# Attention in a layer of two batches and sixteen heads: the value product of a key block made in two parts of 256 query columns, around the second score product

**Profile.** How to read it: one execution, slowest core, us unless ns; L and a number is a source line. 1 busy time by engine, 2 the same in 40 slices (tenths; PEclk the granted TensorE clock), 3 DMA queues, 4 the chain that set the end, 5 groups by cost and what they waited for, 6 DMA issues and landing times.

```text
span 1390.5 us, 23058 instructions
## 1 busy us (share of the span) xinstructions
PE 1205.7 (87%) x7776; PEld 371.6 (27%) x7776; DVE 643.7 (46%) x1148; ACT 1151.5 (83%) x1390; POOL 124.7 (9%) x140
## 2 busy tenths in 40 slices
PE   0897589999989999989999899999899999987795
PEld 0443222222211222212222112222122222445563
DVE  5663234433333344434333333444333333498988
ACT  3563269999998999989999989999999999557472
POOL 3232120000000000000000000000000002130113
PEclk9999899999999999999999999999999999989997
DMA  5122210000010100000000101000000000000003
GB/s 176 46 74 69 82 40 24 24 24 24 24 32 19 33 29 29 24 24 23 23 24 23 30 20 34 29 28 24 24 23 24 23 23 1 1 1 1 0 16 106
DMA packets 31186, 45.08 MB, mean 32 GB/s; under 512 B 4663, under 2 KB 22967, under 8 KB 31095
## 3 DMA queue, kind: packets, MB, share of 16 engines
q1 hardware_dynamic: 31095, 43.73, 10.6%
HBM read 31.00 MB, written 12.58 MB: 31 GB/s over the span
## 4 chain that ended last, share of the span: by engine, by line
ACT 34%; issue 29%; PE 19%; DVE 12%; ACTq 2%; SPq 2%; DMA 1%; POOL 1%; DVEq 0%; POOLq 0%
ACT work L533 31%; PE ps L1244 6%; PE ps L1233 4%; PE ps L1132 3%; PE ps L1125 3%; DVE stats L653 3%; DVE work L1018 1%; PE ps L1252 1%; DVE v_sb L979 1%; DVE y_sb L979 1%; ACTq L530 1%; DMA k_parts<-parts 1%; DVE y_sb L697 1%; PE ps L1118 1%; PE ps L1152 1%
## 5 line engine op out<-in xcount | busy, mean ns | idle before, releaser
L533 ACT ACTIVATE work<-ps 128x1024 f32<-128x1024 f32 x1024 | 973.8, 1021 | 54.2 <-PE ps L1233 44.9
L1244 PE MATMUL ps<-work,v_head 128*32 128x512 f32 x4096 | 552.7, 612 | 0.5 <-ACT work L533 0.5
L1233 PE MATMUL ps<-q_three,k_three 64*128 64x512 f16 x2048 | 400.2, 389 | 72.7 <-ACT work L533 40.9
L790 DVE TENSOR_REDUCE group_max<-ps 128x2 f32<-128x1024 f32 x248 | 303.8, 1225 | 204.1 <-PE ps L1182 204.1
L1233 PEld LDWEIGHTS ps<-q_three,k_three 64*128 64x128 f16 x2048 | 97.9, 92 | 651.1 <-ACT work L533 602.0
L889 DVE COPY square<-ps 128x512 f32<-128x512 f32 x32 | 22.1, 691 | 308.9 <-PE ps L1244 308.9
L1244 PEld LDWEIGHTS ps<-work,v_head 128*32 128x32 f32 x4096 | 80.9, 108 | 131.7 <-issue 126.9
L318 POOL TENSOR_TENSOR v_head<-v_sb,one_col 128x256 f32<-128x256 f32 x32 | 19.6, 612 | 929.2 <-PE ps L1244 929.2
L1182 PE MATMUL ps<-group_sums,q_three 48*128 48x512 f16 x496 | 95.0, 380 | 0.0
L1118 PE MATMUL ps<-ident_sb,token 128*128 128x128 f32 x192 | 29.1, 301 | 53.5 <-DVE token L751 38.1
L441 ACT ACTIVATE square<-work 120x512 f32<-120x512 f32 x32 | 20.1, 628 | 54.9 <-DVE work L759 54.8
(11 more groups left out here) (148 smaller groups left out, 834.1 us busy)
## 6 DMA issues: line engine op xcount, KB each, us to landing
k_three<-k_parts SPq DMA_DIRECT2D x64, 128.0 KB
q_three<-q_parts SPq DMA_DIRECT2D x64, 128.0 KB
x_sb<-in_x SPq DMA_DIRECT2D x8, 512.0 KB, 8.6
k_three<-k_parts SPq DMA_DIRECT2D x64, 64.0 KB
out<-y_sb SPq DMA_DIRECT2D x8, 512.0 KB, 2.9
q_parts<-parts SPq DMA_DIRECT2D x16, 240.0 KB, 2.4
k_parts<-parts SPq DMA_DIRECT2D x16, 240.0 KB, 2.4
k_three<-k_parts SPq DMA_DIRECT2D x64, 60.0 KB
```

What stands on the lines that cost most here:

```text
L533: nc.scalar.activation(probs[:, kb % 4, :].rearrange("p (f a q) -> p f a q", f=2, a=2)[:, :, half, :], ps[:, half * 2:half * 2 + 2, :], AC ...
L790: nc.vector.tensor_reduce(group_max[:, m % 2, :, pair], ps[:, 4:6, :], AX_X, ALU.max).then_inc(s_gmax, 1)
L1233: last = nc.tensor.matmul(ps[:, half * 2 + n, :], kT[m % 3][rows, kb * P:(kb + 1) * P], qT[m % 3][rows, half * CT:(half + 1) * CT], start= ...
L1244: last = nc.tensor.matmul(ps[c * VW:(c + 1) * VW, 6 + m % 2, :], v_head[:, m % 2, kb, :], probs[:, kb % 4, c * CT:(c + 1) * CT], start=(kb ...
```

**Timings so far.**

| | before |
|---|---|
| time, median of 3 runs | 1393.35 us (1393.21 to 1393.75) |
| profiled execution: its own time / its span | 1392.25 us / 1390.5 us |
| TensorE matmul busy | 1205.7 us (87%), 7776 instructions |
| TensorE weight load busy | 371.6 us (27%), 7776 instructions |
| ScalarE busy | 1151.5 us (83%) |
| VectorE busy | 643.7 us (46%) |
| exponentials (L533) | 1024, 973.8 us busy |
| value products (L1244) | 4096, 552.7 us busy |
| score products (L1233) | 2048, 400.2 us busy |

**Reference program.**

```python
x = x + _layernorm(attn(_layernorm(x)))      # x: 2 x 2048 x 256, float32
x = x + _layernorm(ffn(_layernorm(x)))
...
# in attn, h = 16 heads of dh = 16:
q = proj_h(v @ Wq.T); k = proj_h(v @ Wk.T)
vv = transpose((v @ Wv.T).reshape(B, T, h, dh))
sc = (-einsum(q[..., :1], k[..., :1]) + einsum(q[..., 1:], k[..., 1:])) / dh ** 0.5
at = softmax(sc, axis=-1)
out = einsum('bhqk,bhkc->bhqc', at, vv)
```

**Change tried.** For `kb > 0`, the value product of a block is issued as two parts, of the first 256 and the last 256 columns of each chunk of 512 queries. Part 0 stands where the value product stood; part 1 stands behind the score product of half 0 of the next block. Block 0 stays whole, at part 0's place. The semaphore `s_pv` is still raised once for a block, behind its last matmul.

```diff
-            def weigh(g, m, kb):
-
-                pe.wait_ge(s_exp, g * (2 * KB) + (kb * 2 + 2))
-                if kb == 0:
+            def weigh(g, m, kb, part):
+
+                if part == 0:
+                    pe.wait_ge(s_exp, g * (2 * KB) + (kb * 2 + 2))
+                if kb == 0 and part == 0:
                     pe.wait_ge(s_vhead, g + 1)
+                if kb == 0 and part == 1:
+                    return
+                cols = slice(0, CT) if kb == 0 else slice(part * CT // 2, (part + 1) * CT // 2)
 
                 for c in range(QC):
-                    last = nc.tensor.matmul(ps[c * VW:(c + 1) * VW, 6 + m % 2, :], v_head[:, m % 2, kb, :],
-                                            probs[:, kb % 4, c * CT:(c + 1) * CT], start=(kb == 0), stop=(kb == KB - 1))
-                last.then_inc(s_pv, 1)
+                    last = nc.tensor.matmul(ps[c * VW:(c + 1) * VW, 6 + m % 2, cols], v_head[:, m % 2, kb, :],
+                                            probs[:, kb % 4, c * CT:(c + 1) * CT][:, cols], start=(kb == 0),
+                                            stop=(kb == KB - 1 and part == 1))
+                if kb == 0 or part == 1:
+                    last.then_inc(s_pv, 1)
...
                     scores(g, m, kb, 1)
                     if kb > 0:
-                        weigh(g, m, kb - 1)
+                        weigh(g, m, kb - 1, 0)
                     elif not first:
-                        weigh(g - 1, m - 1, KB - 1)
+                        weigh(g - 1, m - 1, KB - 1, 0)
                     if kb + 1 < KB:
                         scores(g, m, kb + 1, 0)
                     elif not last:
                         scores(g + 1, m + 1, 0, 0)
+                    if kb > 0:
+                        weigh(g, m, kb - 1, 1)
+                    elif not first:
+                        weigh(g - 1, m - 1, KB - 1, 1)
                     if kb == 1 and not first:
                         turn_out(g - 1, m - 1)
...
-            weigh(HEADS - 1, 1, KB - 1)
+            for part in range(2):
+                weigh(HEADS - 1, 1, KB - 1, part)
```

**After the run.** Run time went up by 0.84%.

| | before | after |
|---|---|---|
| median of the unprofiled runs | 1393.28 us (1392.39 to 1393.75, 4 runs) | 1404.45 us (1403.79 to 1406.78, 4 runs) |
| ratio after / before | | 1.0084, 95% interval 1.0066 to 1.0101 |
| profiled execution: its span | 1390.5 us | 1402.0 us |
| TensorE matmul busy | 1205.7 us | 1263.5 us |
| ScalarE busy | 1151.5 us | 1163.4 us |

The kernel became 11.2 us slower. The page of the changed kernel first: the total, the busy times, the queue that brings the instructions, and two lines of the costliest groups.

What follows compares the result with a forecast made beforehand. It took ScalarE as the bound, TensorE close behind with 0.14 us slack. 15 us from pair-product blocks plus 2 us behind long gaps made about 17 us, less 2 us for rounding: 1408 us, between 1394 and 1426 us.

Steps and rivals of the forecast that it cites:

- The largest term of the sum: Steps with a pair product, 0.07 us over ScalarE's pace: seven blocks in 31 heads, 15 us.
- ScalarE sets the pace: Where the change acts, ScalarE bounds a head of about 31.0 us, at 0.96 us an exponential; TensorE close behind.
- The earlier score products: Score products come half a value product earlier; claimed worth nothing where ScalarE already runs without gaps.
- A step with a pair product: Seven key blocks a head: TensorE needs about 1.99 us after the split, against ScalarE's 1.92 us.
- its extra of 0.21 us for TensorE: Per block: 0.09 us second passage to values, about as much back, 0.03 us for the second set of weight loads.
- The passage from scores to values: On TensorE, a second one in each block costs about 0.09 us: 0.32 less 0.23 us.
- The slow stretch behind each long gap: Behind TensorE's longer gap once per six heads: perhaps 0.5 us more, five times, 2 us.
- a loss of 15 us: Blocks with a pair product exceed ScalarE's pace by 0.07 us, in seven blocks of 31 heads.

**Why the prediction hit the number and missed the cause.**

The predicted time was 1408 us, and 1404.45 us was measured. The largest term of the sum was wrong all the same.

The main cause of the 11.2 us is the place of TensorE's loop in its program. The split put 224 more instructions ahead of the loop, which begins at instruction 1481 in place of 1257. From there TensorE starts each new pass with a score product and one of the eight instructions of a value product, and then stops a second time at each of the four ways back (the jump from the end of a pass of the loop to the next), for 1.9 to 2.6 us, 9.1 us in all. Eight small matmuls at the start of the changed kernel, which move the loop's head 31 instructions on, took the second stop away and brought the time to 1389.49 us, 0.9988 of the kernel before. Fifty-six of them in the kernel before, its value products whole, brought second stops of 1.5 to 2.4 us, 7.5 us in all, and 1404.22 us, 1.0085 of the kernel before; the change itself measured 1.0084. Together the two runs show that the place does it, not the number of instructions in the loop. The time follows the stops with something on top: the loss at the ways back was 11.9 us for 9.1 us of second stops, and 12.9 us for 7.5 us with whole value products, and in both the granted clock was at 0.50 for longer than in the kernel before.

What TensorE waits for in a stop is its instructions: each stop, first or second, of both kernels that stop twice holds one packet of the instruction queue (16.4 KB, 256 instructions), and TensorE goes on 1.3 to 1.7 us behind the packet's end. Where the second stop is missing, the second packet moves while TensorE works. That the loop's head stands just ahead of the end of such a block is inferred from the count: 1257, where there is one stop, and 1512 differ by 255, and 1481 and 1480, where there are two, by one. The Trainium skill, "Runtime: NRT & Kernel Launch", section "Instruction fetch mechanics", says that instructions come in blocks of 16 KiB (256 instructions), and that a taken branch whose target is not held has to fetch the target's block first. The trace agrees: at the second way back of the changed kernel one packet moved in the stop of 3.35 us and the next in that of 2.55 us, with little work between them.

Point by point:

- "ScalarE sets the pace": wrong. The 0.96 us per exponential was taken for ScalarE's own pace because the timeline of ScalarE showed 32 of them in one unbroken row. In the changed kernel they come 0.90 us apart in the steps without a pair product (the two products for the next head's largest scores). What held the kernel before was a round of two key blocks through both engines: an exponential's start, 1.08 us to the score product that it frees, 0.32 us to the value product, 1.00 us to the next score product, 0.50 us to its exponential, 0.92 us to the one behind it, which frees the next round. That is 3.82 us for two blocks, or 1.91 us each, as measured. Half a value product (0.57 us) in the round would shorten it to about 3.4 us, an estimate (3.82 less 0.43), and then ScalarE's 0.90 us and TensorE's 0.89 us for a score product and half a value product decide.
- The earlier score products, taken to be worth nothing: wrong, and this is the step that failed. The split in the steps without a pair product alone took 0.53 us off a head and brought 1376.02 us, 0.9885 of the kernel before. In the full split this gain, with 0.3 us more where whole value products no longer follow split ones, cancels the loss of 0.76 us a head in the steps with a pair product.
- A step with a pair product, taken as 1.99 us, and 15 us for all of them: the step was right, 2.00 us, and so, within 0.02 us, was its extra of 0.21 us for TensorE (measured: 1.14 us for the two halves in place of 1.00, and 0.09 us for the second passage from scores to values). With the value product split in these steps alone the split costs a head 0.76 us and the kernel took 1412.94 us, 1.0149 of the kernel before. But in the full split an ordinary head went from 31.01 to 30.94 us, so nothing of the 15 us arrived in the total.
- The passage from scores to values, taken as 0.09 us: right, 0.32 us to a value product against 0.23 us to a pair product. The Trainium skill, "TensorEngine Tiling (Array Packing)", section "Key Properties", states that a change of the tiling mode drains TensorE. The rows are in line with it: score and pair products both use row tiles (64*128, 48*128), the value product column tiles (128*32). But the type changes at the same place, from f16 to f32, and no run separates the two.
- The slow stretch behind each long gap, taken as 0.5 us more, five times, 2 us in all: the place was right and the size was not. There are four such ways back and not five, and they cost 11.9 us more, 3.0 us each; the largest part, 9.1 us, are the four second stops, which no sum of instructions' durations contains.

So a loss of 15 us that did not come about stood in for one of 12 us that was taken as 2 us. That the number was near is luck, and says nothing for the reasons.

**What to carry to other kernels.**

An unbroken row of one engine does not make it the limit: compare its distance from start to start with the shortest one seen anywhere (here 0.90 against every fourth at 1.08 us), since records that overlap at their ends hide a small wait. After any change of a kernel with a hardware loop, look at the way back by itself before you judge the change; here moving the loop's head by 31 instructions was worth 15.0 us, more than the 11.2 us that the whole edit cost. Split a long product of an in-order engine where the time behind it is waited for, and leave it whole where that engine is already full.

**What the runs showed of the hardware that was not expected.**

- A way back of TensorE's loop stopped it in every kernel here, for 2.9 us on average (11.5 us for four) up to 3.5 us (14.1 us for four), and a second stop of 1.5 to 2.6 us followed at every way back in the two kernels whose loop began at instruction 1480 or 1481. Each of these stops holds one packet of 16.4 KB of the instruction queue.
- A way back costs more than its stop where the granted clock falls. At the third way back of the kernel before it fell to 0.50, which is 1.2 GHz, while TensorE stood still, and came back about 7 us later; at the fourth it stayed at 1.00. The two heads around the third took 67.23 us, those around the fourth 64.61 us, with a stop that was 0.3 us shorter (3.21 in place of 3.51 us). These stretches of the windows view of the kernel before (busy time of each engine, granted clock, DMA share, GB/s) show both:

```profile
799.00:801.00 2.00, 0.89 (x6) 0.31 (x10) 0.00 (x0) 0.24 (x1) 0.00 (x0) 0.50 0.34 102
...
990.00:992.00 2.00, 0.97 (x10) 0.26 (x10) 0.00 (x0) 0.55 (x1) 0.00 (x0) 1.00 0.39 98
```

Why it fell in the one and not in the other, after stops of the same kind, stays open. In the profiled executions the kernel before had the fall at three of its four ways back and the changed kernel at all four, so one such difference, some 2.6 us, is among the 11.9 us of the ways back there. The second stops are 9.1 us of it, and the shorter first stops give 2.3 us back (11.62 in place of 13.95 us). That makes 9.4 us; the other 2.5 us are put down to nothing that was measured. With the second stops taken out of the changed kernel, the time at 0.50 fell from some 27 to some 10 us and the heads around the ways back from 278.44 to 263.65 us, 14.8 us for stops of 9.1 us: a second stop costs more than its own length.
